# Splitting the store of the last pointwise image around the first loads of a 13x13 depthwise convolution

## What was changed

- ScalarE issues the loads of the pointwise weights and the identity, ahead of its own constants; SP keeps the three vector loads. The first image is loaded in three parts instead of two, the first of them 3 blocks of 14.
- The store of the second image is split by channels: first 80 channels, then, once these, the first image and the zero edges have landed, the window loads of group 0 (into buffer 3, which holds nothing of the two images), then the store of the other 112 channels, then the window loads of group 1. The first block no longer waits for the rest of the store, for group 0 and 1, or for the store of the feed-forward taps: their semaphores live on into the second block, which waits there.
- The bias of the depthwise stage goes through device memory in the first block, and the output tiles are cleared there too. TensorE waits for its output banks to be cleared one by one.
- Window buffers are taken in the order 3, 0, 1, 2; the stage behind starts its turn accordingly. Some semaphores are merged, or made further out.

```diff
 def prepare(...):
-        x_loaded = [[m.sem(f"x_loaded{b}_{part}") for part in range(2)] for b in range(B)]
+        X_PARTS = [(0, 3), (3, 7), (7, PJ // 2)], [(0, 7), (7, PJ // 2)]
+        x_loaded = [[m.sem(f"x_loaded{b}_{part}") for part in range(len(X_PARTS[b]))] for b in range(B)]
 ...
         @block.sync
-                             (bcv[CT:CT + 1, 6:10:3, :], dram(vecs, V["pw_b"] * C, [[0, 1], [3 * C, 2], [1, C]])),
-                             (wpw[0:CT], by_part(ins["pw_wt"])), (keep.ident[:, :], ins["ident"])):
+                             (bcv[CT:CT + 1, 6:10:3, :], dram(vecs, V["pw_b"] * C, [[0, 1], [3 * C, 2], [1, C]]))):
                 sp.dma_start(dst, src).then_inc(pw_loaded, 16)
 ...
+            sp.dma_start(over.fold[:, :], ins["fold"]).then_inc(bias_moved, 16)
+            sp.wait_ge(tables_ready, 3)
+            sp.dma_start(bias_d, sd[0:1, 1, :]).then_inc(bias_moved, 16)
+            sp.wait_ge(bias_moved, 2 * 16)
+            for half in range(2):
+                sp.dma_start(over.bias[half * HALF:min((half + 1) * HALF, OUTP)],
+                             dram(bias_d, half * QH, [[0, (HALF, TP)[half]], [GC, GROUPS], [1, QH]])
+                             ).then_inc(bias_moved, 16)
             sp.wait_ge(written, MARGINS)
-            for b in range(B):
-                sp.wait_ge(ps_free, (b + 1) * BLOCKS)
-                store_pairs(sp, xpw, b, xp[b], 0, C, xpw_stored)
+            sp.wait_ge(ps_free, BLOCKS)
+            store_pairs(sp, xpw, 0, xp[0], 0, C, xpw_stored)
+            sp.wait_ge(ps_free, B * BLOCKS)
+            split = Handover.AHEAD * GC + SET
+            store_pairs(sp, xpw, 1, xp[1][:, :, 0:split], 0, split, first_stored)
+            sp.wait_ge(zeros_stored, 48 * len(planes))
+            sp.wait_ge(xpw_stored, PAIRS)
+            sp.wait_ge(first_stored, PAIRS)
+            load_windows(sp, tiles.windows[Tiles.SPARE], xpw, K13, 0, GC, over.loaded[0])
+            store_pairs(sp, xpw, 1, xp[1][:, :, split:C], split, C - split, over.rest_stored)
+            load_windows(sp, tiles.windows[0], xpw, K13, GC, GC, over.loaded[1])
             sp.wait_ge(rest_taken, len(batches))
-            sp.dma_start(taps_d, ffn_taps[:, :]).then_inc(stored, 16)
-            sp.wait_ge(bias_ready, 1)
-            sp.dma_start(bias_d, sd[0:1, 1, :]).then_inc(stored, 16)
-            sp.wait_ge(xpw_stored, PAIRS * B)
-            sp.wait_ge(stored, 2 * 16)
+            sp.dma_start(taps_d, ffn_taps[:, :]).then_inc(over.taps_stored, 16)
+            sp.wait_ge(bias_moved, 4 * 16)
 ...
         @block.scalar
+            for dst, src in ((wpw[0:CT], by_part(ins["pw_wt"])), (keep.ident[:, :], ins["ident"])):
+                act.dma_start(dst, src).then_inc(pw_loaded, 16)
             for dst, src in ((colv[:, :, :], ins["vec_cols"]), (dwk[:, :, :], by_part(ins["dwk_w"])),

 def depthwise(...):
-        win, out, bands = tiles.windows, tiles.out, tiles.bands
+        win = [tiles.windows[(Tiles.SPARE + u) % WINDOWS] for u in range(WINDOWS)]
 ...
         @block.sync
-            for g in range(WINDOWS):
+            sp.wait_ge(over.rest_stored, PAIRS)
+            for g in range(Handover.AHEAD, WINDOWS):
                 load_windows(sp, win[g], src, K13, g * GC, GC, loaded[g])
```

More of the change, by code:

```diff
@@ L209 @@
     WINDOWS, BANDS, OUTS = 4, 2, 2
+    SPARE = WINDOWS - 1
     def __init__(self, m, B, name, windows=WINDOWS):
@@ L292, in __init__, with prepare @@
         self.select = select or m.sb(f"{name}_select", [2 * ROWSR, TW, 128])
-def prepare(nc, B, ins, keep, tables13, tables5, tiles, taps_d, xpw, bias_d, planes):
+class Handover:
+    AHEAD = 2
+    def __init__(self, m, longer, zeros_stored):
+        self.ffn_taps = m.sb("ffn_taps_built", [2 * ROWSR, C * STEPS[5]])
+        self.bias = m.sb("dw_bias", [OUTP, GROUPS, QH])
+        self.fold = m.sb("fold_halves", [OUTP, TP])
+        self.loaded = [longer.sem(f"dw_windows_begun{g}") for g in range(self.AHEAD)]
+        self.rest_stored = longer.sem("xpw_last_channels_stored")
+        self.taps_stored = longer.sem("ffn_taps_stored")
+        self.zeros_stored = zeros_stored
+def prepare(nc, B, ins, keep, tables13, tables5, tiles, taps_d, xpw, bias_d, planes, over):
     with ExitStack() as ctx:
@@ L312, in prepare @@
         t5 = m.sb("taps5", [CT, 2, KT, T5, 2])
-        ffn_taps = m.sb("ffn_taps_built", [2 * ROWSR, C * STEPS[5]])
+        ffn_taps = over.ffn_taps
         assert KT * HW <= TW * COLUMN and B == tiles.BANDS
@@ L346, in prepare @@
         weights_ready = m.sem("pointwise_weights_ready")
-        bias_ready = m.sem("dw_bias_ready")
-        taps13_ready = m.sem("taps13_ready")
-        taps5_ready = m.sem("taps5_ready")
+        tables_ready = m.sem("taps13_then_taps5_then_dw_bias_ready")
         turned_ready = m.sem("taps_in_psum")
@@ L358, in prepare @@
         ps_free = m.sem("pw_bank_free")
-        stored = m.sem("prep_stored")
         xpw_stored = m.sem("xpw_stored")
-        zeros_stored = m.sem("zeros_stored")
+        first_stored = m.sem("xpw_first_channels_stored")
+        bias_moved = m.sem("dw_bias_moved")
+        zeros_stored = over.zeros_stored
         block = ctx.enter_context(nc.Block())
@@ L390, in _ @@
                              (bcv[:, 3, :], dram(vecs, V["pw_g"] * C, [[0, CT + 1], [1, C]])),
-                             (bcv[CT:CT + 1, 6:10:3, :], dram(vecs, V["pw_b"] * C, [[0, 1], [3 * C, 2], [1, C]])),
-                             (wpw[0:CT], by_part(ins["pw_wt"])), (keep.ident[:, :], ins["ident"])):
+                             (bcv[CT:CT + 1, 6:10:3, :], dram(vecs, V["pw_b"] * C, [[0, 1], [3 * C, 2], [1, C]]))):
                 sp.dma_start(dst, src).then_inc(pw_loaded, 16)
             for b in range(B):
[L395 to L398, removed]
+                for part, (lo, hi) in enumerate(X_PARTS[b]):
+                    at, size = 2 * PXC * lo, 2 * PXC * (hi - lo)
+                    sp.dma_start(xin[b][0:CT].rearrange("p (k n) -> p k n", k=KT)[:, :, at:at + size],
+                                 dram(ins["x"], b * C * HW + at, [[HW, CT], [CT * HW, KT], [1, size]])
                                  ).then_inc(x_loaded[b][part], 16)
@@ L448, in _ @@
             pool.wait_ge(selected, 2)
+            for u in range(Tiles.OUTS):
+                pool.memset(flat(tiles.out[u]), 0.0).then_inc(selected, 1)
+            pool.wait_ge(selected, 2 + Tiles.OUTS)
         @block.tensor
@@ L466, in _ @@
                 for i in range(BLOCKS):
-                    if i % (BLOCKS // 2) == 0:
-                        pe.wait_ge(x_loaded[b][i // (BLOCKS // 2)], 16)
+                    for part, (lo, hi) in enumerate(X_PARTS[b]):
+                        if i == lo:
+                            pe.wait_ge(x_loaded[b][part], 16)
                     n = b * BLOCKS + i
@@ L481, in _ @@
                 if b == 0:
-                    pe.wait_ge(taps13_ready, 1)
+                    pe.wait_ge(tables_ready, 1)
                     turn_taps(0, FIRST5)
-            pe.wait_ge(taps5_ready, 1)
+            pe.wait_ge(tables_ready, 2)
             turn_taps(FIRST5, len(batches))
@@ L539, in _ @@
                 link(dve.tensor_add(mid, mid, c1[:, k:k + 1]))
-            dve.sem_inc(taps13_ready, 1)
+            dve.sem_inc(tables_ready, 1)
             dve.wait_ge(taps5_loaded, 16 * 7)
@@ L558, in _ @@
                     link(dve.tensor_scalar(plain, plain, colv[:, k, gain:gain + 1], None, ALU.mult))
-            dve.sem_inc(taps5_ready, 1)
+            dve.sem_inc(tables_ready, 1)
             dve.wait_ge(root, 3)
@@ L567, in _ @@
             link(dve.tensor_sub(own[2], bcv[0:1, 7:9, :], own[2]))
-            dve.tensor_add(sd[0:1, 1, :], sh[0:1, 1, :], sh[0:1, 2, :]).then_inc(bias_ready, 1)
+            dve.tensor_add(sd[0:1, 1, :], sh[0:1, 1, :], sh[0:1, 2, :]).then_inc(tables_ready, 1)
             take_rest(0, FIRST5)
@@ L628, in _, with depthwise @@
             act.wait_ge(column_by_act, TW // 2)
-def depthwise(nc, B, src, tables13, tables5, tiles, bias_d, fold_in, inside_in, dst, sums_dst):
+def depthwise(nc, B, src, tables13, tables5, tiles, over, inside_in, dst, sums_dst):
     SB = NT * B
@@ L641, in depthwise @@
         WINDOWS, OUTS = Tiles.WINDOWS, Tiles.OUTS
-        win, out, bands = tiles.windows, tiles.out, tiles.bands
+        win = [tiles.windows[(Tiles.SPARE + u) % WINDOWS] for u in range(WINDOWS)]
+        out, bands, fold, bias = tiles.out, tiles.bands, over.fold, over.bias
         sq = m.sb("dw_squares", [OUTP, NT, 1, B, PART, SL])
@@ L647, in depthwise @@
         both = m.sb("dw_sums_of_both", [TP, NT, B * 2 * SL])
-        fold = m.sb("fold_halves", [OUTP, TP])
-        bias = m.sb("dw_bias", [OUTP, GROUPS, QH])
         NB = 4
@@ L653, in depthwise @@
         fold_ps = band_ps[0]
-        const_loaded = m.sem("dw_constants_loaded")
         ps_cleared = m.sem("dw_banks_cleared")
-        out_cleared = m.sem("dw_outputs_cleared")
```

(31 more changed lines are left out.)

## The program it belongs to

```python
# x: (16, 192, 56, 56) float32
def L0(x, ...):
    y = einsum('bchw,oc->bohw', x, pw_w)              # pointwise, 192 -> 192
    x_pw = bn(y, pw_g, pw_b, pw_m, pw_v) + x
    out = bn(dwconv(x_pw, dwk_w), dwk_g, ...)         # depthwise 13x13
    out = out + bn(x_pw * dw1_w, dw1_g, ...)
    return gelu(out)

def L1(x, ...):
    # layer norm, depthwise 5x5 mix, attention with a scan along rows and columns (wkv),
    # projection, layer norm, depthwise 5x5 mix, feed-forward of 4 * 192 channels
    ...
    return tok.transpose(0, 2, 1).reshape(B, C, H, W)

out = L1(L0(x))
```

## Where the time went without the edit

| | |
|---|---|
| time, median of 3 | 946.34 us (942.34 to 947.53) |
| profiled execution's own time | 943.2 us |
| its span, slowest core (core 5) | 941.3 us |
| busy, share of the span | TensorE 71%, VectorE 60%, ScalarE 55%, GpSimd 35% |
| spans of the cores | 929.4 to 941.3 us |
| stretch 80 to 90 us | TensorE busy 0.00 us, DMA 76 GB/s |
| stretch 90 to 100 us | TensorE busy 0.00 us, DMA 215 GB/s |

### Its profile

One profiled execution on the slowest core, in us unless ns is written; L12 is line 12 of the kernel. 1 busy time (PEld: TensorE's weight loads), 2 busy tenths in 40 slices (PEclk: granted clock), 3 DMA queues, 4 the chain that ended last, 5 costly groups with the idle time before them and its releaser, 6 DMA issues. The chain is left out here.

```text
span 941.3 us, 14229 instructions; the slowest of 8 cores (929.4 to 941.3 us)
## 1 busy us (share of the span) xinstructions
PE 665.3 (71%) x5310; PEld 523.8 (56%) x5310; DVE 565.3 (60%) x754; ACT 514.5 (55%) x1089; POOL 327.9 (35%) x306
## 2 busy tenths in 40 slices
PE   2982799971981595882772682187708999999997
PEld 2981688851871352221332582066707888888886
DVE  4513255565990078999999971299803555555554
ACT  1662356541641277797787884353504565656563
POOL 5401000000000067798888610630212353535252
PEclk9985799995996697897895886588957999999999
DMA  8875745233456914032000026576479900000000
GB/s 174 259 187 142 241 145 176 101 129 112 133 151 143 180 18 76 1 74 45 0 0 0 1 47 151 176 194 217 126 156 180 191 17 31 15 30 16 30 15 30
DMA packets 62508, 96.76 MB, mean 103 GB/s; under 512 B 9632, under 2 KB 45713, under 8 KB 62385
## 3 DMA queue, kind: packets, MB, share of 16 engines
q1 hardware_dynamic: 58810, 91.92, 37.8%
q0 software_dynamic: 1248, 3.65, 1.6%
q10 hardware_dynamic: 2381, 0.28, 0.4%
HBM read 60.61 MB, written 35.22 MB: 102 GB/s over the span
## 5 line engine op out<-in xcount | busy, mean ns | idle before, releaser
L1883 POOL TENSOR_TENSOR hidden_part<-hidden_whole,hidden_part 128x448 fp32r<-128x448 f32 x84 | 93.9, 1153 | 153.0 <-ACT hidden_part L1862 153.0
L256 PE MATMUL omni_ps<-conv_windows,conv_bands 114*56 114x112 f32 x1536 | 82.2, 266 | 30.8 <-DVE conv_windows L1019 29.5
L256 PEld LDWEIGHTS omni_ps<-conv_windows,conv_bands 114*56 114x56 f32 x1536 | 77.0, 133 | 38.7 <-issue 32.4
L1772 PE MATMUL f_out_ps<-hidden_part,ffn_wv_parts 128*128 128x448 f32 (+1 forms) x420 | 92.3, 375 | 0.7 <-POOL hidden_part L1883 0.7
L1772 PEld LDWEIGHTS f_out_ps<-hidden_part,ffn_wv_parts 128*128 128x128 f32 (+1 forms) x420 | 73.3, 180 | 14.7 <-POOL hidden_part L1883 5.4
L256 PE MATMUL dw_ps<-conv_windows,conv_bands 116*56 116x112 f32 (+1 forms) x1536 | 79.2, 261 | 0.0
L256 PEld LDWEIGHTS dw_ps<-conv_windows,conv_bands 116*56 116x56 f32 x1536 | 73.9, 131 | 9.0 <-ACT conv_out L833 7.3
L1918 DVE TENSOR_SCALAR hidden_whole<-f_hid_ps 128x448 f32<-128x448 f32 x84 | 52.2, 622 | 32.6 <-POOL hidden_part L1883 20.6
L1074 ACT ACTIVATE conv_out<-omni_ps 120x224 f32<-120x224 f32 x96 | 29.2, 377 | 65.3 <-PE omni_ps L256 39.5
L1322 PE MATMUL proj_ps<-mixT_ends,kvr_weights_ends 128*128 128x448 f32 x126 | 64.1, 592 | 0.0
L765 DVE COPY conv_bands<-dw_band_ps 128x512 f32<-128x512 f32 x42 | 27.4, 687 | 60.6 <-PE dw_band_ps L226 60.6
(11 more groups left out here) (206 smaller groups left out, 1613.7 us busy)
## 6 DMA issues: line engine op xcount, KB each, us to landing
conv_windows<-x_pointwise SPq DMA_DIRECT2D x48, 208.0 KB
conv_windows<-y_gelu SPq DMA_DIRECT2D x28, 288.0 KB
conv_windows<-tok SPq DMA_DIRECT2D x24, 288.0 KB
x_pointwise<-conv_windows SPq DMA_DIRECT2D x8, 672.0 KB
y_gelu<-conv_out SPq DMA_DIRECT2D x48, 112.0 KB
att_mix<-conv_out SPq DMA_DIRECT2D x48, 112.0 KB
ffn_mix<-conv_out SPq DMA_DIRECT2D x48, 112.0 KB
ffn_mix<-ffn_mix SPq DMA_DIRECT2D x8, 672.0 KB
```

Of the source, the lines that this page charges most:

```text
L256: mm = pe.matmul(bank[half * HALF:half * HALF + TP, :, :, lo:hi], bands[0:ROWS[k], at:at + TP], windows[0:ROWS[k], :, half * SETS + q // S ...
L1772: return pe.matmul(bank, rounded(w), rounded(x), start=start, stop=stop)
L1883: pool.tensor_tensor(rounded(kk[n % 2][1][:, h, :]), whole[h % KW], kk[n % 2][0][:, h, :], ALU.subtract).then_inc(kl_ready, 1)
```

## A guess before measuring

Transfers and one issuing queue, not an engine, were taken to bound the front. Products 4 us earlier and a shorter handover would move TensorE's depthwise start from 100.67 to 90, gaining 10.7 us: 935.5 us, range 930 to 941.

## Timing with the edit

About level: a run takes 0.36% less time than it did.

The changed kernel takes 940.63 us (median of 15 runs) beside 942.98 us for the kernel before (15 runs). The ratio is 0.9964, with a 95% interval of 0.9951 to 0.9978: faster by 0.36%, about 3.4 us, where 10.8 us (935.5 from 946.34) was forecast. The gain is less than half of that.

A forecast was written before the change was run, and what follows sets the result against it.

The forecast's parts named there:

- one half of it: Front of the first block: weights and identity issued by ScalarE let products start near 13.5 to 14.5; 4 us counted.
- the handover: Last product to depthwise start: loads start near 67, SP's issue ends at 88, and 2 for the barrier give 90.
- the three vectors are the last constants and should land at about 8 us: Constant loads before weight preparation: with weights and identity on ScalarE, vectors land last at about 8, instead of identity at 13.25.
- The 4 us counted for it: Pointwise products: gain from the earlier start, 18.53 to near 13.5 to 14.5, carried through to the end of image two.
- the last product, forecast for 58 us: End of the second image's products on TensorE: 58 instead of 61.90, after the 4 us gain.
- the 5.3 us taken as the chain from the preparation to the first product: Weight preparation to first product: 18.53 - 13.25 = 5.3 us, used to place the products' new start.
- 9 us for the first 80 channels: Second image's store before the window loads: 80 of 192 channels, 0.42 x 21.7 = 9 us, so loads start near 67.
- the windows of group 0 were to land at 84: First 13x13 windows: 17.1 us to land after loads start near 67, so 84.
- SP's issue as what sets the end of the stage: End of first stage: SP's issue of 7.5, 3.5, 7.5 and 2.35, in all 21, ends at 88; 90 with barrier.
- The strongest way to the other side: SP's queue: later store pieces and loads interleave with group 0, stage ends behind 100 us, kernel takes 949; slower had chance 0.03.

## Looking back

### Why the prediction was wrong: one half of it had the wrong sign

**The main cause.** The change does two things. Splitting the last store and loading the first windows in between works, and together with the smaller first piece of the input it is worth about 5.7 us: with the constants' loads put back on SP and all the rest kept, the kernel took 937.57 us, a ratio of 0.9940 (0.9920 to 0.9960) to the kernel before. On the mean of the cores the depthwise stage then starts 6.2 us earlier, 4.7 of them from the handover (from the last product to the depthwise start) and 1.5 from products that no longer wait for the input. Having ScalarE issue the pointwise weights and the identity costs 2 to 3 us: made alone in the kernel before it gave 1.0033 (1.0013 to 1.0053), and the changed kernel is 0.0024 above the one without it. Together they give the measured 0.9964, or 3.4 us.

**The step that failed: "the three vectors are the last constants and should land at about 8 us".** In the changed kernel they landed at 13.5 to 17.9 us. The forecast took the wait of the weight preparation, which ended at 13.25 us with the identity's load, for a matter of the identity's late issue at 6.02 us. The identity did end that wait, but only as the last behind the two vector loads of 97 rows: its last 7 packets of 112 started at 11.95 to 12.16 us, right behind the last 768 B packet of vectors and weights at 11.88. The vectors' 194 packets of 768 B pass at about 20 a microsecond, 36 ns each, through what is by these numbers one DMA engine. Undisturbed, the last of them has started by 11.0 to 12.6 us, whether SP or ScalarE issues the weights and the identity. When the two vectors were loaded in 96 rows and one row instead, the preparation started at 5.6 to 8.3 us. Taking the identity out of that queue could thus win nothing. The 4 us counted for it weren't there, and the last product, forecast for 58 us, ended at 65.15 on the slowest core (63.2 on the mean of the eight). A reading beside it was off, too: the 5.3 us taken as the chain from the preparation to the first product held a wait for the input, and the preparation itself needs 4.4 (17.16 to 21.58 us after the change).

**The sign.** In SP's queue, weights and identity stood between the vectors and the input's big loads. Without them the input is next, and the last vector packets are slowed once it is under way: the preparation starts at 13.6 to 18.0 us instead of 12.1 to 13.8, and the products 1.5 us later on the mean of eight cores, 3.1 on the slowest. Against the kernel with the two loads back on SP it is 3.0 us on the mean (20.2 for 17.2), of which 1.6 are left at the depthwise start (93.2 for 91.6). With SP held until the constants had landed, and ScalarE still issuing its share, the preparation was back at 11.7 to 12.7 us and the kernel took 938.01 us (0.9942). So the tail needs the input under way, and ScalarE's own traffic alone doesn't make it. It isn't the input's start time either: its first packet came at 7.8 to 8.9 us before the change and at 7.1 to 9.1 after it. Whether the two loads shield the vectors by their place in SP's queue, or add to the load from ScalarE's once the input runs, stays open. The delay hits half of the cores (13.6 to 14.7 us on four, 17.2 to 18.0 on the others), and the slowest of eight counts; that this is why the times spread, 937.4 to 943.3 us in 14 of 15 runs of the changed kernel and 934.8 to 938.8 in six with the constants back on SP, is my reading and not shown.

**The handover was right in mechanism, and nearly in size.** The forecast had 9 us for the first 80 channels, and it took from 65.15 to 73.4; the windows of group 0 were to land at 84, and did so at 83.7. It named SP's issue as what sets the end of the stage, with 21 us for it, and it took from 73.51 to 94.96, 21.5 us, with TensorE starting at 95.47. Two of its terms were off and nearly cancelled, which is luck: the rest of the store took 5.66 us and not 3.5, the store of the taps 0.55 and not 2.35. A second test: with the eight loads of group 1 issued one block later, the distance from the last product to the depthwise start fell from about 30 to 22.6 us on the mean, and the kernel took 936.14 us (0.9909). The distance before the change was mis-sized slightly the other way: 38.8 us on the profiled core, but 36.1 on the mean of the eight, as four cores had it at 32.5 to 34.4.

**The strongest way to the other side**, store and loads blocking SP until the stage ends behind 100 us, didn't come about: eight loads took SP 6.7 and 8.4 us, where 7.5 was counted for each.

**The starting point.** 946.34 us for the kernel before was the median of 3 runs; over 15 runs it takes 942.98. So the forecast was counted down from a number 3.4 us too high, and that 940.63 us still lies within its 930 to 941 is luck: the same 10.8 us from 942.98 would have given 932.2.

### What to carry to other kernels

A wait that several transfers feed is named after the one that came last; before you move that one, look at what it queued behind, and count the packets per microsecond of each load ahead of it. Take care with a row count of 97, one more than a tile of 96: load the 96 rows and the one row apart. But look at what the faster load then lets loose: alone, this made the kernel slower (1.0042), as the input started earlier and held up other small loads. The order in which small loads and big ones are issued is part of the critical path, too: let what the first computation needs land before the bulk starts, in all queues, since here one wait in SP's queue, on top of the vectors loaded apart, was worth 1.4%.

### What the runs showed of the hardware that was not expected

- Two loads of 97 rows of 768 B ran at about 20 packets a microsecond in all, 36 ns each; as 96 rows plus one, 184 packets of vectors and bias started within 2 us (from 2 to 4 us) on core 1.
- Small packets fare badly beside a bulk load. ScalarE's seven loads for the 5x5 taps, 56 KB between them, landed at 8.6 to 9.2 us with no input under way, at 10.8 to 12.6 in the kernel before, and at 34.2 to 35.6 when the input was issued from 3.3 us on. In the kernel before with ScalarE's two extra loads, 768 B packets that had taken 36 ns took 168 to 715 ns, averaged over each microsecond, once the input ran. Which part of the path they queue in isn't shown by these traces, and stays open.
- The Trainium skill says in "DMA: Bandwidth & Descriptors", section "Queues, rings and completion order", that each DMA engine takes turns between its queues packet by packet. Here, with ScalarE issuing its two added loads and the input held back, the last constant had landed by 11.5 to 12.6 us, no later than the 12.0 to 13.7 of the kernel before; what taking turns cost the vectors by itself no run here shows.
- Issuing has a length of its own: 8 window loads of 208 KB took SP 6.7 us when the queue was empty and 8.4 us behind a store. TensorE stood 11.8 us with its windows landed (83.7 to 95.5) while SP issued; with eight of these loads issued later, the depthwise stage started 7.3 us sooner behind the last product.
